# Register reads spread over ScalarE's pauses, rank products ahead of the last row transpositions, roots two tiles later, and side copies at other steps in a four-stage conditional sequence kernel

## Chip, cores, metric

One core of one Trainium2 chip. The metric is the device time of one execution in microseconds (us). TensorE is PE in the profile, its weight loads are PEld; VectorE is DVE, ScalarE is ACT, GpSimd is POOL, SyncE is SP. A name with a q (ACTq, SPq) is the engine's queue: register reads, branches and the issue of transfers.

## The reference

The input x has 64 samples of 32 tokens of 128 numbers. Four layers run one after the other.

```python
# L0: two Gram-Schmidt bases of 32 columns, a gated low-rank response
U_o, V_o = gram_schmidt(U), gram_schmidt(V)
basis = U_o @ V_o.T
h1 = relu(x.mean(axis=1) @ gate_w1.T + gate_b1)
strength = sigmoid(h1 @ gate_w2.T + gate_b2) * sigmoid(safety_score[:, None])
x = x + strength[:, None, :] * (x @ basis @ basis.T[:, :R] @ resp_w.T + resp_b + safety_bias)
# L1: layer norm, norm over tokens, style per subject, two of eight experts per token
h = layernorm(x) * ln_g + ln_b
h = (h - h.mean(1)) * rsqrt(h.var(1) + 1e-08)
gamma, beta = split(style(subj_emb[subject_ids]))
h = h * (softplus(gamma) + 1e-08) + beta
gates, idx = top_k(softmax(h @ router_w), 2)
x = x + sum over the two experts e of gates * (relu(h @ exp_w1[e] + exp_b1[e]) @ exp_w2[e] + exp_b2[e])
# L2: one of eight experts per sample, residual and layer norm
r = gelu(x @ Wi[e] + bi[e]) @ Wo[e] + bo[e] + x
x = (r - r.mean(-1)) * rsqrt(r.var(-1) + 1e-12) * gamma2[e] + beta2[e]
# L3: each four neighbours turned by the sample's theta and phi
x = stack([x0*ct + x1*st, -x0*st + x1*ct, x2*cp + x3*sp, -x2*sp + x3*cp])
```

## The kernel before

The 2048 rows of x form 16 tiles of 128. Samples are sorted by their second expert at the start, and every tile is gathered in that order. Each engine has one program, written out by hand in the order in which it runs; semaphores are the only ties between engines. An instruction that waits holds all that stands behind it on its engine.

**First stage (to about 68 us).** U and V go through Gram-Schmidt side by side, 32 columns in four panels of eight (`R`, `PK`). For each column VectorE subtracts and multiplies (L1153, L1160), ScalarE makes the norm, and TensorE replicates what the next panel needs. Between the columns TensorE and ScalarE do other work, placed by hand: `GS_XT` says at which column step TensorE transposes which tile of x, `GS_MLP` where the six steps of the small networks stand, `GS_RESP` where the four groups of the response are multiplied; `beside(i)` (L651) is ScalarE's list of copies by step. The sort of samples by expert (L1181 to L1183: less, place, perm) stands on VectorE ahead of the first panel's pivots (L1145); its result maps the gathers of x, which GpSimd issues.

**Second stage (to about 144 us).** Layer norm, token norm, style, then the router. VectorE turns logits into two one-hot choices (`both`, L1318). TensorE multiplies `both` by a triangle and by ones (L966, L967), the rank products: they count, for every token, how many stand ahead of it with the same expert. VectorE reads the totals (L1331) and computes places and expert blocks; ScalarE and GpSimd make token blocks (L765, L566, L568), TensorE turns them into a map. In the same time the rows of h are brought into DRAM: TensorE transposes four groups of four tiles (L962) into two PSUM banks in turn, ScalarE copies each group out (L741, `hrow`), SP stores it. From the third group on, TensorE has to wait for the copy that empties the bank.

ScalarE needs 40 numbers in registers for the second-expert stage: 22 row starts (`starts2`, from cst2) and 18 expert numbers (`expert2`, from bex2i). It reads them between Sin (L734) and the first row copy:

```python
starts2 = [act.value_load(cst2[0:1, j:j + 1], min_val=0, max_val=NT) for j in range(NB2)]
for j in range(RING, NB2):
    expert2.append(act.value_load(bex2i[0:1, j:j + 1], min_val=0, max_val=E - 1))
for g in range(GROUPS):
    act.wait_ge(hrow_ps, g + 1)
    act.activation(g128(hrow, g), ...)
```

**First experts (to about 221 us).** 39 blocks (`NB1`) of 128 rows of one expert each: GpSimd gathers the rows (L585), TensorE multiplies up (L1001) and down (L1021), ScalarE and VectorE apply relu, VectorE adds the bias (es, L1389), SP stores es to DRAM (L397, `store`). A run of products of ones (L863) stands ahead of the blocks on TensorE. In the last four steps SP first loads weights for the next stage (L403, `first_weights2`), then stores es.

**Second experts and output (to the end).** For each of 16 tiles GpSimd gathers the two expert rows per token (L598), VectorE combines them with x (L1412, L1414), TensorE transposes (L1043). 22 blocks (`NB2`) follow, each with the rows of four samples: up (L1001), Gelu on ScalarE (L796), down (L1068). VectorE measures mean and variance (`measure`, L1424 to L1432), GpSimd raises two tiles' variances to the power -1/2 (`power`, L580, the root), VectorE scales, rotates and adds (`scaled`, `rotated`, `turned`, L1443 to L1464). `power(m)` stands on GpSimd behind the gathers of tile 5 + 2m; `scaled(m)` on VectorE in step 2m + 3. A ring of four tiles (`RING`) holds what is measured and not yet scaled. The first 16 blocks go to the output over SP, one transfer per sample (L423, 64 in all, each behind a register read; slots that hold no sample issue a transfer that is skipped); the last six (`SCATTERED`) over GpSimd (L605). SP then waits for all of GpSimd's (L429).

## Time and profile before

| What | us |
|---|---|
| median of three runs | 325.92 |
| lowest and highest | 324.42, 326.5 |
| the profiled execution | 326.62 |
| its span | 324.9 |
| outside the span | 1.7 |
| mean granted TensorE clock, of 1 | 0.869 |

| Engine | busy us | share of the span |
|---|---|---|
| PE | 218.3 | 67% |
| PEld (beside PE) | 177.2 | 55% |
| DVE | 174.7 | 54% |
| POOL | 131.6 | 41% |
| ACT | 128.4 | 40% |

Times inside the profile count from the start of the span. A row of a timeline groups like neighbours: its start, how long they take together, and in brackets the idle time of the engine before the first of them with what ended it. "Issue" there is a time in which the engine waited for nothing that the profile shows: its queue was busy with register reads or issues. The chain of waits follows the last instruction back to what released it.

### The profile page before, as it was taken

The page shows a single profiled execution, that of the slowest core. Times are in us where ns is not written, and L with a number is a line of the kernel's source. Part 1 is how long each engine was busy: PE and PEld are TensorE (multiplying, and loading weights), DVE is VectorE, ACT ScalarE, POOL GpSimd, SP SyncE. Part 2 cuts the span into 40 slices and gives each one's busy share as a digit, 9 for nine tenths or more (in the row PEclk, how much of TensorE's full clock was granted, in tenths as well). Part 3 has the DMA queues.
Part 4 walks back from the last instruction along what each step waited for, and adds up shares of the span by engine and source line. Part 5 has one row for each costly group of instructions (what it writes and reads, how often), then busy time and mean ns, then how long its engine had stood idle before and what let it go on. Part 6 is the DMA issues. An engine that isn't in the chain of part 4 may idle for free.

```text
span 324.9 us, 6383 instructions
## 1 busy us (share of the span) xinstructions
PE 218.3 (67%) x1442; PEld 177.2 (55%) x1442; DVE 174.7 (54%) x677; ACT 128.4 (40%) x390; POOL 131.6 (41%) x202
## 2 busy tenths in 40 slices
PE   3674199872582005388999999998469578679900
PEld 2043174362252005257999999994158467569800
DVE  3963485378987007823555555550114565667850
ACT  1422053435612011614666666651027344257500
POOL 4577714004230100765544544400753665511280
PEclk9999999996595555589999999999698998999965
DMA  1111499333410004112455555534123433343010
GB/s 27 34 40 53 140 335 311 88 80 83 87 33 0 1 0 138 23 32 67 104 103 110 102 108 115 100 92 131 48 81 105 115 116 114 111 117 116 19 40 0
DMA packets 34023, 28.62 MB, mean 88 GB/s; under 512 B 7122, under 2 KB 26620, under 8 KB 33988
## 3 DMA queue, kind: packets, MB, share of 16 engines
q1 hardware_dynamic: 28420, 17.53, 21.9%
q0 software_dynamic: 2976, 5.97, 7.5%
q10 hardware_dynamic: 2592, 4.72, 4.9%
q8 instruction: 14, 0.23, 0.3%
q14 instruction: 21, 0.17, 0.2%
HBM read 23.54 MB, written 5.05 MB: 88 GB/s over the span
## 4 chain that ended last, share of the span: by engine, by line
PE 45%; DVE 18%; issue 8%; POOL 6%; ACTq 5%; DMA 5%; ACT 4%; another core or an unknown queue 3%; SPq 2%; POOLq 0%; DVEq 0%
PE bank L1001 15%; PE bank L1021 10%; PE bank L1068 5%; ACTq L736 3%; PE bank L863 3%; DMA big<-expert_rows,sloti 3%; PE bank L906 2%; ACTq L738 2%; POOL ohp L566 2%; DMA expert_rows<-es 1%; DVE panels L1160 1%; DVE x1r L1250 1%; PE bank L997 1%; POOL out_dram L605 1%
## 5 line engine op out<-in xcount | busy, mean ns | idle before, releaser
L585 POOL DMA_INDIRECT hg<-h_rows,map x39 | 36.9, 947 | 36.4 <-PE bank L997 30.6
L1021 PE MATMUL bank<-w,hid 128*128 x312 | 41.6, 276 | 0.6 <-issue 0.4
L1001 PE MATMUL bank<-hgT,ws 128*128 128x128 f32 x312 | 41.3, 275 | 0.7 <-DVE hgT L1371 0.7
L598 POOL DMA_INDIRECT big<-expert_rows,sloti x32 | 31.1, 973 | 26.2 <-DMA expert_rows<-es 17.3
L1021 PEld LDWEIGHTS bank<-w,hid 128*128 128x128 f32 x312 | 37.9, 192 | 1.3 <-issue 1.1
L1001 PEld LDWEIGHTS bank<-hgT,ws 128*128 128x128 f32 x312 | 37.9, 192 | 0.9 <-DVE hgT L1371 0.9
L751 ACT ACTIVATE hid<-bank,bh 128x128 f32<-128x128 f32 x78 | 24.3, 363 | 33.2 <-PE bank L1001 21.4
L1379 DVE TENSOR_SCALAR hid<-bank,bh 128x128 f32<-128x128 f32 x78 | 23.7, 346 | 21.8 <-PE bank L1001 19.2
L796 ACT ACTIVATE hid<-bank,bh 128x128 f32<-128x128 f32 x88 | 25.2, 373 | 20.3 <-PE bank L1001 10.1
L863 PE MATMUL bank<-ones 128*128 128x512 bf16 x80 | 28.3, 491 | 5.5 <-ACT trs L628 3.5
L1001 PE MATMUL bank<-big,ws 128*128 x176 | 26.3, 296 | 5.4 <-issue 2.8
L1001 PEld LDWEIGHTS bank<-big,ws 128*128 128x128 f32 x176 | 22.7, 202 | 8.6 <-issue 8.0
L1068 PE MATMUL bank<-wo,hid 128*128 x176 | 25.1, 289 | 2.4 <-ACT hid L796 2.4
L761 ACT ACTIVATE ws<-w 128x512 f32 x39 | 24.6, 630 | 3.3 <-ACT boT L771 0.7
L1068 PEld LDWEIGHTS bank<-wo,hid 128*128 128x128 f32 x176 | 22.9, 203 | 3.1 <-issue 3.0
L580 POOL TENSOR_TENSOR rs<-ve,mhalf 128x2 f32<-128x2 f32 x11 | 8.0, 727 | 31.8 <-DVE ve L1429 31.8
L863 PEld LDWEIGHTS bank<-ones 128*128 128x128 bf16 x80 | 10.1, 134 | 19.8 <-issue 7.9
L1412 DVE SCALAR_TENSOR_TENSOR big<-big,gates,x1r 128x128 f32<-128x128 f32 x16 | 5.6, 351 | 24.6 <-DMA big<-expert_rows,sloti 24.6
L698 ACT ACTIVATE gsn<-panels 128x1 f32<-128x1 f32 x32 | 6.4, 201 | 31.2 <-DVE panels L1145 20.0
L479 POOL DMA_INDIRECT big<-in_x_dram,mapx x16 | 15.6, 974 | 7.4 <-issue 4.4
L962 PE MATMUL bank<-ident,big 128*128 128x128 f32 x16 | 3.9, 426 | 21.2 <-ACT big L741 21.2
L1389 DVE TENSOR_TENSOR es<-bank,b2blk 128x128 f32<-128x128 f32 x39 | 11.3, 291 | 12.6 <-PE bank L1021 12.6
(323 smaller groups left out, 391.2 us busy)
## 6 DMA issues: line engine op xcount, KB each, us to landing
ws<-in_L_cond_Wi_dram ACTq DMA_DIRECT2D x18, 256.0 KB
b2blk<-in_L_cond_exp_b_dram SPq DMA_DIRECT2D x39, 64.0 KB
expert_rows<-es SPq DMA_DIRECT2D x39, 64.0 KB
w<-in_L_cond_exp_w_dram SPq DMA_DIRECT2D x1, 2048.0 KB, 14.4
gb<-in_L_cond_gamma_dram SPq DMA_DIRECT2D x22, 64.0 KB, 2.8
gb<-in_L_cond_beta_dram SPq DMA_DIRECT2D x22, 64.0 KB, 3.1
h_rows<-big SPq DMA_DIRECT2D x4, 256.0 KB, 2.2
ws<-in_L_cond_Wi_dram SPq DMA_DIRECT2D x4, 256.0 KB
```

Of the source, the lines that this page charges most:

```text
L479: pool.indirect_dma_start(out=X[:, i, :], out_offset=None, in_=x.rearrange("s t d -> (s t) d"), in_offset=bass.IndirectOffsetOnAxis(ap=map ...
L585: pool.indirect_dma_start(out=hg[:, b % RING, :], out_offset=None, in_=hdram, in_offset=bass.IndirectOffsetOnAxis(ap=map1[:, b:b + 1], axi ...
L598: pool.indirect_dma_start(out=yg[:, i, k, :], out_offset=None, in_=edram, in_offset=bass.IndirectOffsetOnAxis(ap=sloti[:, i, k:k + 1], axi ...
L751: last = act.activation(hid[:, u, c, :], ps[2 + u][:, c * P:(c + 1) * P], ACT.Relu, bias=bh1[:, c, b:b + 1])
L761: act.activation(ws[:, r, :], row_of(w1, e), ACT.Copy).then_inc(w1_ready, 1)
L796: last = act.activation(hid[:, u, c, :], ps[2 + 2 * (c // 2) + u][:, c % 2 * P:(c % 2 + 1) * P], ACT.Gelu, bias=bh2[:, c, j:j + 1])
L863: mm(ps[bank][:], ones[:], ones[:].unsqueeze(1).to_broadcast([P, 4, P]), start=True, stop=True)
L1001: last = mm(ps[2 + 2 * (c // 2) + u][:, c % 2 * P:(c % 2 + 1) * P], ws[:, w, c * P:(c + 1) * P], rows, start=True, stop=True)
L1021: last = mm(ps[6 + u][:, 0:D], hid[:, u, c, :], w2[:, bass.ds(e, 1), c, :], start=(c == 0), stop=(c == FC - 1))
L1068: last = mm(ps[6 + u][:, 0:D], hid[:, u, c, :], wo[:, bass.ds(e, 1), c, :], start=False, stop=(c == FC - 1))
L1379: last = dve.tensor_scalar(hid[:, u, c, :], ps[4 + u][:, (c - FC // 2) * P:(c - FC // 2 + 1) * P], bh1[:, c, b:b + 1], 0.0, ALU.add, ALU.max)
L1389: dve.tensor_tensor(es[:, r % RING, :], ps[6 + u][:, 0:D], b2blk[:, r % RING, :], ALU.add).then_inc(es_ready, 1)
```

## The change

It has six parts, and no instruction is added or taken out on TensorE, VectorE or ScalarE; the names of lines shift by up to 11.

1. ScalarE's 40 register reads leave the place ahead of the row copies. Ten of expert2 stand behind the copies, the other eight and six of starts2 ahead of the first hidden block, sixteen of starts2 behind Gelu's table.
2. The rank products stand ahead of the fourth group of row transpositions.
3. The three operations of the sort stand behind the first column's products.
4. Tiles 13 to 15 of x, two steps of the small networks, the last response group and several ScalarE copies get other steps; three copies (graw, gabs, betaT) move behind the exponential of zs, with a semaphore `abs_ready`; the last product of the fold goes to PSUM bank 4.
5. SP stores es ahead of the weights of the next stage, and the last two of these weights come behind all stores.
6. The ring of measured tiles is eight long (`RN`); roots stand behind the gathers of tile 7 + 2m, scaling in step 2m + 5.

```diff
+RN = 8
...
-        GS_XT = (8, 9, 10, 11, 12, 13, 14, 16, 17, 18, 19, 20, 21, 22, 24, 25)
-        GS_MLP = (13, 18, 20, 22, 27, 29)
-        GS_RESP = (24, 26, 28, 30)
+        GS_XT = (8, 9, 10, 11, 12, 13, 14, 16, 17, 18, 19, 20, 21, 21, 22, 22)
+        GS_MLP = (13, 18, 20, 22, 25, 27)
+        GS_RESP = (24, 26, 28, 29)
...
             def step1(b, r):
-                if b >= NB1 - RING:
+                store(b, r)
+                if NB1 - RING <= b < NB1 - 2:
                     first_weights2(b)
-                store(b, r)
...
             blocks(NB1, step1)
+            first_weights2(NB1 - 2)
+            first_weights2(NB1 - 1)
...
-                if m >= RING // 2:
-                    pool.wait_ge(n_yb, m - RING // 2 + 1)
+                if m >= RN // 2:
+                    pool.wait_ge(n_yb, m - RN // 2 + 1)
...
                 gather_y(i)
-                if i >= 5 and i % 2 == 1:
-                    power((i - 5) // 2)
-            for m in range((TILES - 4) // 2, NB2 // 2):
+                if i >= 7 and i % 2 == 1:
+                    power((i - 7) // 2)
+            for m in range((TILES - 6) // 2, NB2 // 2):
...
             act.activation(zexp[:], zs[:], ACT.Exp, scale=-1.0).then_inc(z_exp, 1)
+            act.activation(graw[:], ps[5][:, 0:NS], ACT.Identity, bias=col[:, c_sg:c_sg + 1])
+            act.activation(gabs[:], ps[5][:, 0:NS], ACT.Abs, bias=col[:, c_sg:c_sg + 1]).then_inc(abs_ready, 1)
+            act.activation(betaT[:], ps[5][:, NS:2 * NS], ACT.Identity, bias=col[:, c_sbt:c_sbt + 1])
+            act.wait_ge(abs_ready, 1)
...
-            act.wait_ge(cst2_ready, 1)
-            starts2 = [act.value_load(cst2[0:1, j:j + 1], min_val=0, max_val=NT) for j in range(NB2)]
-            for j in range(RING, NB2):
-                expert2.append(act.value_load(bex2i[0:1, j:j + 1], min_val=0, max_val=E - 1))
             for g in range(GROUPS):
...
+            for j in range(RING, RING + 10):
+                expert2.append(act.value_load(bex2i[0:1, j:j + 1], min_val=0, max_val=E - 1))
...
             for b in range(RING - 1):
                 weights1(b, b)
+            for j in range(RING + 10, NB2):
+                expert2.append(act.value_load(bex2i[0:1, j:j + 1], min_val=0, max_val=E - 1))
+            act.wait_ge(cst2_ready, 1)
+            starts2 = [act.value_load(cst2[0:1, j:j + 1], min_val=0, max_val=NT) for j in range(6)]
             blocks(NB1, hidden)
...
             act.activation(gelu0, mhalf[:], ACT.Gelu)
+            for j in range(6, NB2):
+                starts2.append(act.value_load(cst2[0:1, j:j + 1], min_val=0, max_val=NT))
...
+            rows_of_h(0)
+            rows_of_h(1)
+            rows_of_h(2)
             pe.wait_ge(onehots, 1)
             mm(ps[3][:, 0:P], tri[:], both[:].rearrange("p i e -> p (i e)"), start=True, stop=True)
             mm(ps[3][:, P:2 * P], ones[:], both[:].rearrange("p i e -> p (i e)"), start=True, stop=True).then_inc(rank_ps, 1)
+            rows_of_h(3)
...
-            dve.wait_ge(key_ready, 1)
-            link(dve.tensor_scalar(less[:], keyrow[:], key[:], None, ALU.is_lt))
-            link(dve.tensor_reduce(place[:], less[:], AX.X, ALU.add))
-            dve.tensor_scalar(perm[:], io64[:], place[:], None, ALU.is_equal).then_inc(perm_ready, 1)
             pivots(0)
...
                 products(p, k)
+                if i == 0:
+                    dve.wait_ge(key_ready, 1)
+                    link(dve.tensor_scalar(less[:], keyrow[:], key[:], None, ALU.is_lt))
...
-            for j in range(NB2 + 2):
+            for j in range(NB2 + 4):
...
-                if j >= 3 and j % 2:
-                    scaled((j - 3) // 2)
-                    rotated((j - 3) // 2)
-                    turned((j - 3) // 2)
+                if j >= 5 and j % 2:
+                    scaled((j - 5) // 2)
+                    rotated((j - 5) // 2)
+                    turned((j - 5) // 2)
```

The instructions' order shows the moves; a number behind an x says how often a row is repeated. First ScalarE in the second stage before: Sin (trig), the reads (cst, bex2i), the row copies (big<-bank), the token blocks (tokb), then weights and the first hidden block (hid).

```order
L734 ACTIVATE trig<-angw 64x4
L736 TENSOR_LOAD cst
L736 ISA x2
...
L738 TENSOR_LOAD bex2i
L738 ISA x2
L741 ACTIVATE big<-bank 128x512 x4
L765 ACTIVATE tokb<-eqb 128x2x39 x16
...
L761 ACTIVATE ws<-w 128x512
L751 ACTIVATE hid<-bank,bh 128x128 x2
```

And ScalarE at the same place in the changed kernel.

```order
L735 ACTIVATE trig<-angw 64x4
L738 ACTIVATE big<-bank 128x512 x4
L741 TENSOR_LOAD bex2i
L741 ISA x2
...
L764 ACTIVATE tokb<-eqb 128x2x39 x16
...
L760 ACTIVATE ws<-w 128x512
L777 TENSOR_LOAD bex2i
...
L779 TENSOR_LOAD cst
L779 ISA x2
L750 ACTIVATE hid<-bank,bh 128x128 x2
```

The four row copies moved ahead of every read; reads now stand behind them and between the weight copies and the first hidden block. TensorE in the same stage before: logits (rout), row transpositions (ident,big), rank products (both).

```order
L955 MATMUL bank<-rout,big 128x8 x4
L962 MATMUL bank<-ident,big 128x128 x16
L966 MATMUL bank<-both,tri 128x128
L967 MATMUL bank<-both,ones 128x128
L974 MATMUL bank<-bexp,brow 128x39 x4
```

And TensorE there in the changed kernel.

```order
L968 MATMUL bank<-ident,big 128x128 x12
L975 MATMUL bank<-both,tri 128x128
L976 MATMUL bank<-both,ones 128x128
L968 MATMUL bank<-ident,big 128x128 x4
L984 MATMUL bank<-bexp,brow 128x39 x4
```

The rank products moved ahead of the last four of the sixteen transpositions. The last place is GpSimd in the second-expert stage, before: gathers of expert rows, roots (rs), and at the end the output rows.

```order
L589 MEMSET big 128x128
L598 DMA big<-expert_rows,sloti 128x128 x12
L580 TENSOR_TENSOR rs<-ve,mhalf 128x2
L598 DMA big<-expert_rows,sloti 128x128 x4
...
L580 TENSOR_TENSOR rs<-ve,mhalf 128x2 x5
L605 DMA out_dram<-w,map 2048x128 x2
L580 TENSOR_TENSOR rs<-ve,mhalf 128x2
L605 DMA out_dram<-w,map 2048x128 x4
```

And GpSimd there in the changed kernel.

```order
L592 MEMSET big 128x128
L601 DMA big<-expert_rows,sloti 128x128 x16
L583 TENSOR_TENSOR rs<-ve,mhalf 128x2
L601 DMA big<-expert_rows,sloti 128x128 x4
...
L583 TENSOR_TENSOR rs<-ve,mhalf 128x2 x6
L608 DMA out_dram<-w,map 2048x128 x2
L583 TENSOR_TENSOR rs<-ve,mhalf 128x2
L608 DMA out_dram<-w,map 2048x128 x4
```

Sixteen gathers stand ahead of the first root instead of twelve, and six roots behind the last gather instead of five.

## Rows read from the trace of the kernel before

**Rows 1.** Page, part 4: shares of the chain that ended last, by engine
```profile
PE 45%; DVE 18%; issue 8%; POOL 6%; ACTq 5%; DMA 5%; ACT 4%; another core or an unknown queue 3%; SPq 2%; POOLq 0%; DVEq 0%
```

**Rows 2.** Windows: stretch, us, engines' busy us, PE clock, DMA share, GB/s
```profile
98.00:123.30 25.30, 4.07 (x19) 3.33 (x18) 5.96 (x29) 3.68 (x7) 1.82 (x4) 0.50 0.06 18
...
144.00:221.00 77.00, 75.46 (x662) 74.17 (x662) 42.25 (x155) 48.32 (x116) 34.06 (x37) 1.00 0.49 102
```

**Rows 3.** Timeline of ACT, 97 to 140: start, length, instruction, [idle before <-releaser]
```profile
100.39 0.21 ACT L734 ACTIVATE trig<-angw 64x4 f32<-64x4 f32 x1
120.45 1.08 ACT L741 ACTIVATE big<-bank 128x512 f32<-128x512 f32 x2 [19.85 <-issue]
```

**Rows 4.** Source L736: ns min/median/max, first and last start
```profile
L736 ACTq TENSOR_LOAD <-cst x22: 271/274/472, 98.8 to 110.4; - x22
```

**Rows 5.** Timeline of DVE, 97 to 146
```profile
103.61 0.29 DVE L1318 TENSOR_TENSOR both<-o 128x128 bf16<-128x128 f32 x1
...
104.91 0.14 DVE L1326 TENSOR_SCALAR trig<-trig 64x1 f32<-64x1 f32 x1
123.31 0.29 DVE L1331 COPY tot<-bank 128x128 f32<-128x128 f32 x1 [18.27 <-PE bank L967]
```

**Rows 6.** Timeline of ACT, 130 to 147
```profile
131.21 2.63 ACT L765 ACTIVATE tokb<-eqb 128x78 bf16<-128x78 bf16 x16 [7.51 <-DVE eqb L1354]
...
145.21 0.62 ACT L751 ACTIVATE hid<-bank,bh 128x128 f32<-128x128 f32 x2 [8.40 <-issue]
```

**Rows 7.** Timeline of ACT, 218 to 234
```profile
232.47 0.28 ACT L784 ACTIVATE big<-bank 128x128 f32<-128x128 f32 x1 [11.54 <-issue]
```

**Rows 8.** Timeline of POOL, 97 to 146
```profile
105.12 1.82 POOL L561 TENSOR_TENSOR trigs<-trig,oh 64x176 f32<-64x176 f32 x4 [10.36 <-DVE trig L1326]
```

**Rows 9.** Timeline of DVE, 6 to 12
```profile
6.88 0.25 DVE L1181 TENSOR_SCALAR less<-keyrow,key 64x64 f32<-64x64 f32 x1 [2.12 <-POOL keyrow L464]
...
7.68 0.41 DVE L1145 COPY panels<-bank 128x256 f32<-128x256 f32 x1
```

**Rows 10.** Timeline of DVE, 213 to 229
```profile
220.80 0.29 DVE L1389 TENSOR_TENSOR es<-bank,b2blk 128x128 f32<-128x128 f32 x1 [0.82 <-PE bank L1021]
```

**Rows 11.** Chain of waits, 218 to 237: start us, us, what
```profile
221.67 4.75 DMA expert_rows<-es
```

**Rows 12.** Page, part 6: DMA issues, KB each, median us to landing
```profile
h_rows<-big SPq DMA_DIRECT2D x4, 256.0 KB, 2.2
ws<-in_L_cond_Wi_dram SPq DMA_DIRECT2D x4, 256.0 KB
```

**Rows 13.** Timeline of POOL, 226 to 286
```profile
227.24 0.95 POOL L598 DMA_INDIRECT big<-expert_rows,sloti  x1 [17.32 <-DMA expert_rows<-es]
...
262.41 0.71 POOL L580 TENSOR_TENSOR rs<-ve,mhalf 128x2 f32<-128x2 f32 x1 [1.84 <-DVE ve L1429]
...
270.05 0.72 POOL L580 TENSOR_TENSOR rs<-ve,mhalf 128x2 f32<-128x2 f32 x1 [1.85 <-DVE ve L1429]
...
282.52 0.95 POOL L598 DMA_INDIRECT big<-expert_rows,sloti  x1 [0.30 <-issue]
```

**Rows 14.** Timeline of DVE, 300 to 325
```profile
305.54 0.60 DVE L1443 SCALAR_TENSOR_TENSOR big<-big,rs,gb 128x128 f32<-128x128 f32 x2
...
309.09 0.60 DVE L1443 SCALAR_TENSOR_TENSOR big<-big,rs,gb 128x128 f32<-128x128 f32 x2
```

**Rows 15.** Timeline of SP's queue, 256 to 290 and 290 to 325
```profile
256.94 33.29 SPq L423 DMA_DIRECT2D out_dram<-w  x36
...
289.91 21.95 SPq L423 DMA_DIRECT2D out_dram<-w  x29
```

**Rows 16.** Waits of SP's queue: us in total, times, longest
```profile
SPq L423 <- DVE w L1464: 36.5, 3, 34.4
...
SPq L429 <- DMA out_dram<-w,map: 6.3, 1, 6.3
```

**Rows 17.** Timeline of DVE, 253 to 254
```profile
253.30 0.35 DVE L1412 SCALAR_TENSOR_TENSOR big<-big,gates,x1r 128x128 f32<-128x128 f32 x1 [3.18 <-DMA big<-expert_rows,sloti]
```

59 lines of the change are left out of this document (28 added, 31 removed).

## The prediction

> **What bounds the kernel now.** I read the chain of waits first. It is a relay, not one full engine: PE has 45% of it, DVE 18%, "issue" 8% and ScalarE's queue, which does nothing here but read registers and issue transfers, 5% [rows 1]. So the question for each part of the change is which relay leg it shortens, and I looked at the timeline of the engines on that leg.
>
> The largest leg with no arithmetic is 98.00 to 123.30: 25.3 us in which TensorE works 4.07 us and VectorE 5.96 us [rows 2]. ScalarE's own rows show why: Sin ends at 100.60, then ScalarE is idle for 19.85 us "on issue" until the first copies of h's rows at 120.45 [rows 3]. The first 22 of the reads begin between 98.8 and 110.4 [rows 4], one each 11.6/21 = 0.55 us; all 40 fill the time to 120.45, (120.45 - 98.8)/40 = 0.54 us a read. TensorE waits with it, because the third group of transpositions reuses a bank that the first copy must empty, and VectorE, which had the one-hot choices ("both") ready at 103.90, waits 18.27 us for the rank products that stand behind the last transposition [rows 5].
>
> The first-expert blocks (144 to 221) keep TensorE 75.46 of 77.00 us busy at a granted clock of 1.00 [rows 2]. No part touches them. The second-expert stage is again a relay: gathers on GpSimd, combine on VectorE, blocks on TensorE, roots on GpSimd, back to the gathers.
>
> **The change part by part** (all against the profiled execution: 326.62 us, 324.9 of them span; the median of the runs shown is 0.7 lower).
>
> *Reads and rank products, -18.2 us.* The reads leave the stretch ahead of the row copies, which then start at about 100.6. Two copies of 0.6 us free the banks, the third transposition group runs while VectorE is still choosing, and the rank products wait only for "both" at 103.90. They take about 0.1 us each. But VectorE, in its own order, finishes the trig copies (to 105.05, [rows 5]) before it reads the totals, so the totals move from 123.31 to about 105.07: 18.24 us. Moving the products ahead of the fourth group is worth little once the copies are early; at most one group, 1 us.
>
> Now the reads' new places. Ten of them, 10 x 0.54 = 5.4 us, follow the four copies. TensorE delivers the last group after the rank products at about 105, its copy ends near 106, and the reads near 111.5. What waits behind them is ScalarE's copies of the token blocks, released today 131.21 - 123.31 = 7.9 us after the totals [rows 5, 6], so at about 113: 1.5 us to spare. Fourteen, 7.6 us, stand between the three weight copies and the first hidden block, where ScalarE is idle 8.40 us today [rows 6]: 0.8 us to spare. Without that cover they cost up to 7.6. Sixteen, 8.7 us, follow Gelu's table, where 11.54 us are idle [rows 7]. I cost all 40 at nothing, with +3 as upper bound for the first two places together.
>
> The trace has 0.54 us a read, with its address arithmetic [rows 4]. The Trainium skill (DMA: Bandwidth & Descriptors, section "Latency and other measured facts") puts the floor of a tensor load at about 600 ns; by it fourteen would fill 8.4 us, the whole pause, and the sum would change by nothing or some tenths.
>
> One meeting is new. GpSimd's trig products run from 105.12 for 1.82 us in four operations [rows 8], beside an idle VectorE today; after the change VectorE's rank chain starts in the same moment. The trace has no such pair at this place, so the price is between 0 and 1.82 us. I take 0, since one of the four is 0.46 us and the chain's later operations meet none, and leave 1.8 in the range. The Trainium skill (SBUF — State Buffer, section "Terms") says that the two share a port pair, locked for a whole instruction, and that the loser blocks; by that rule the gain is 16.4 instead of 18.2.
>
> *Perm behind the first products, -0.8 us.* Today VectorE waits 2.12 us for the key row, sorts from 6.88 on, and only then copies the first panel at 7.68 [rows 9]. Afterwards the panel copy and its products fill that wait, and the sort's 0.80 us run beside them: the panel comes 0.8 earlier, while mapx and the gathers of x move by about as much or nothing. Bounds 0 and -1.
>
> *Side copies and tables, 0.* TensorE multiplies the same number of times in panels 2 and 3, and is the chain there; work is taken from the end of panel 3 and put ahead of it. The copies behind the exponential delay ScalarE by three small operations; the new wait there (abs_ready) is on ScalarE's own last copy, and only the style gains stand behind it, which are needed after the fold. Two releases there are called "unknown queue", so I keep +-3 for it.
>
> *First-stage stores, -2.0 us.* The last es is ready at 221.09 [rows 10]; SP issues its store at 221.67 [rows 11], because the fourth of its weight loads stands ahead of it. GpSimd's first expert gather waits 17.32 us for that landing and starts at 227.24 [rows 13]. Stores first means 221.67 - 221.13 = 0.5 us earlier for certain. More may come from the landing: the last store takes 4.75 us [rows 11], where the stores of h's rows take 2.2, and four weight loads of 256 KB go through the same queue beside it [rows 12]; two of them now follow. So the bounds are -0.5 and -(0.5 + 4.75 - 2.2) = -3.05; I take -2.0, a little past the middle, since two of the four loads still go ahead. The two moved loads come about a microsecond later on SP's queue, for the third and fourth blocks of the next stage, which wait for the gathers from 227.24 on in any case [rows 13].
>
> *Roots two tiles later, -7.3 us.* Today GpSimd stops after 12 gathers, waits for the first variance, and from then on four gathers and a root take (270.05 - 262.41) = 7.64 us [rows 13]. A gather needs 0.95 + 0.30 [rows 13], so four and a root of 0.72 could take about 5.9: the other 1.8 us is waiting. With the root two tiles later, 16 gathers go out unbroken and four groups of 5.9 follow, so the last gather ends at about 271 instead of 283.47: 12.4 us less. VectorE's part gives some back: the tail's scale and rotation of each pair come one pair of measures later (305.54 to 309.09, 3.55 us, [rows 14]). GpSimd's rows would end 12.4 - 3.55 = 8.9 us earlier.
>
> But SP's output is next. It issues 64 stores from 256.94 to 311.54, waiting only 36.5 - 34.4 = 2.1 us of it after the first [rows 15, 16]. Half of that I put to each half: 35 issues from 256.94 to 289.91, while gathers run most of the time, come to (32.97 - 1.0)/35 = 0.91 us each, the 28 behind them to (21.63 - 1.1)/28 = 0.73. The first one waits for the first pair turned, which is now two steps later; those steps no longer contain the 3.18 us wait for a gather [rows 17], so I take 2.4 us later: 259.3. Thirteen issues at 0.91 to 271, fifty at 0.73, then 0.3 for the last issue and a landing of 2.5 give 310.3. Today the last landing, GpSimd's rows, is at 311.86 + 6.3 = 318.2 [rows 15, 16]. That is -7.9 if SP bounds, -8.9 if it doesn't; I take -7.3 for what collides. At 0.83 us, its mean over the whole stage, SP lands at 314.6, -3.6; at 0.91 throughout, 319.4, a loss of 1.
>
> Sum: 18.2 + 0.8 + 0 + 2.0 + 7.3 = 28.3; 326.6 - 28.3 = 298.3 profiled, 297.6 for the median.
>
> **The rivals.**
> 1. *SP's output eats the last part.* Its issue rate stays 0.83 to 0.9 and the last part gives 0 to 3.6: 302 to 305.6. For: SP is busy there from end to end today [rows 15, 16]. Against: its issues do get faster when the gathers end.
> 2. *More than the sum.* SP keeps pace, the store landing shrinks by 2.9 and the "unknown" waits shorten: 290 to 294. For: those waits are 3% of the chain [rows 1], 9 us. Against: nothing in the change aims at them.
> 3. *The reads come back.* ScalarE reaches the block stage late, by up to 3 us: about 300.6. It starts where the slack of 0.8 or 1.5 us is used up. Against: each fits by the rows.
> 4. *Rank products still wait.* If a transposition group waits for the copies as now, 18.2 goes: 316. Against: the copies come first in ScalarE's order.
> 5. *Slower: the clock.* TensorE's clock is 0.50 in the leg that shrinks [rows 2] and 1.00 in the blocks. Were the clock to stay at its lower level into the blocks, each of the 39 blocks, 77.00/39 = 1.97 us, would take up to twice as long: +77 us for all, and the change is lost from 28.3/1.97 = 14 blocks on. For: less time separates the earlier products from the blocks. Against: the warm-up products ahead of the blocks stay, and TensorE pauses less than before.
>
> **How the numbers follow.** Forecast (294 to 301): 0.62. Rival 1: 0.17. Rival 2: 0.13. Rival 3: 0.04 (inside the range). Rival 4 and smaller losses: 0.02. Rival 5: 0.02. The range 291 to 305 leaves out the far ends of rivals 2 and 4 and all of 5. A change of 1% is 3.3 us, about what can be told here: only rival 5 is slower, and a result within 1% needs the gain of the reads to fail and another part with it: faster 0.96, same 0.02, slower 0.02.
>
> **What would show it.** ScalarE's row copies at 100 to 106 and no idle time of 20 us there; VectorE's totals near 105; block stage starting near 125; the last es store ahead of the last weight loads and a gather wait about 2 us shorter; 16 gathers before the first root and about 6 us from root to root; SP's issues the last to land. It is wrong if ScalarE is idle "on issue" ahead of the token copies or the first hidden block, if SP's issues stay at 0.85 us or more, or if the last stage is shorter by less than 4 us.

## The result, and the profile after

The change made the kernel faster, but by less than half of what was forecast: 312.6 us (median of ten runs, 309.34 to 314.15) against 325.55 us for the kernel before beside it. The ratio is 0.9583 with a 95% interval of [0.9546, 0.9619]: 4.2% faster, 13 us, where 28 were forecast, and outside the range of 291 to 305. The profiled execution took 314.27 us, 312.5 of it span; it is a slow one, 1.6% above the fastest, but its first Gelu in the last stage comes as late in a fast execution of x6 (19.9 us, stage 105.5 us instead of 106.9), a kernel with the same last stage.

The relay is still what bounds it. Page, part 4, of the kernel after, shares of the chain by engine, as [rows 1] for before:

```profile
PE 55%; DVE 18%; issue 10%; POOL 6%; ACT 3%; DMA 3%; another core or an unknown queue 2%; POOLq 0%; ACTq 0%; SPq 0%; DVEq 0%
```

ScalarE's queue is gone from the chain (5% before), so the reads are off the path. "issue" is larger: one piece of it, 9.37 us from 217.38 on, is the wait of TensorE in the last stage that is shown below.

**The leg of the reads.** Timeline of ScalarE in the kernel after (start, length, instruction, idle before it and what ended it), as [rows 3] and [rows 6]:

```profile
98.01 0.20 ACT L735 ACTIVATE trig<-angw 64x4 f32<-64x4 f32 x1
98.12 1.05 ACT L738 ACTIVATE big<-bank 128x512 f32<-128x512 f32 x2
...
111.06 2.63 ACT L764 ACTIVATE tokb<-eqb 128x78 bf16<-128x78 bf16 x16 [7.60 <-DVE eqb L1365]
...
125.08 0.63 ACT L750 ACTIVATE hid<-bank,bh 128x128 f32<-128x128 f32 x2 [8.14 <-issue]
```

The row copies follow Sin at once, where 19.85 us of idle stood. The token blocks still wait for VectorE and not for the ten reads ahead of them. The pause ahead of the first hidden block is 8.14 us against 8.40, and the last of the fourteen reads starts at 123.2, so they fit into it. VectorE, as [rows 5]:

```profile
101.23 0.29 DVE L1329 TENSOR_TENSOR both<-o 128x128 bf16<-128x128 f32 x1
...
102.53 0.14 DVE L1337 TENSOR_SCALAR trig<-trig 64x1 f32<-64x1 f32 x1
102.59 0.27 DVE L1342 COPY tot<-bank 128x128 f32<-128x128 f32 x1
```

The totals follow the trig copies without a gap: the wait of 18.27 us is gone.

**The blocks.** Windows of the kernel after (us, busy time of each engine, PE clock, DMA share, GB/s), from the router's maximum to the totals and from the first es to the last, as [rows 2]:

```profile
95.74:102.59 6.85, 3.88 (x18) 2.92 (x17) 5.89 (x30) 3.36 (x6) 0.00 (x0) 0.50 0.38 115
130.47:203.16 72.69, 72.03 (x627) 71.71 (x627) 40.95 (x150) 46.59 (x112) 30.20 (x33) 0.98 0.53 102
```

The clock is 0.98 in the blocks: the slower rival (a clock that stays at its lower level) did not happen.

**The stores.** The last es on VectorE, SP's queue, and a piece of the chain, of the kernel after, as [rows 10, 11]:

```profile
202.87 0.29 DVE L1400 TENSOR_TENSOR es<-bank,b2blk 128x128 f32<-128x128 f32 x1 [0.82 <-PE bank L1031]
```
```profile
202.08 1.44 SPq L398 DMA_DIRECT2D expert_rows<-es  x2
204.27 1.68 SPq L404 DMA_DIRECT2D ws<-in_L_cond_Wi_dram  x2
```
```profile
203.19 1.53 DMA expert_rows<-es
205.55 0.95 POOL big L601
```

The last es ends at 203.16, its store is the last step on the path and lands in 1.53 us instead of 4.75; the two moved loads stand behind it.

**The last stage.** GpSimd, ScalarE and TensorE in the kernel after, three timelines:

```profile
205.55 0.95 POOL L601 DMA_INDIRECT big<-expert_rows,sloti  x1 [13.54 <-DMA expert_rows<-es]
206.81 0.95 POOL L601 DMA_INDIRECT big<-expert_rows,sloti  x1 [0.31 <-issue]
...
224.31 0.95 POOL L601 DMA_INDIRECT big<-expert_rows,sloti  x1 [0.30 <-issue]
232.96 0.74 POOL L583 TENSOR_TENSOR rs<-ve,mhalf 128x2 f32<-128x2 f32 x1 [7.70 <-DVE ve L1440]
```
```profile
210.63 0.28 ACT L787 ACTIVATE big<-bank 128x128 f32<-128x128 f32 x1 [7.62 <-issue]
...
225.46 0.37 ACT L799 ACTIVATE hid<-bank,bh 128x128 f32<-128x128 f32 x1 [11.47 <-issue]
```
```profile
213.47 1.15 PE L1011 MATMUL bank<-big,ws 128*128 x8 [0.31 <-issue]
...
226.74 2.07 PE L1078 MATMUL bank<-wo,hid 128*128 x8 [9.37 <-issue]
```

The reader is to see one coincidence. The products that the first Gelu reads end at 213.47 + 1.15 = 214.62, and TensorE goes on to the next block's at 216.00. Gelu (L799) begins at 225.46: 10.8 us later, for no reason that the profile names ("issue"). ScalarE's queue is not busy with the sixteen reads then, as the last of them starts at 209.1. The sixteenth gather of GpSimd's unbroken row ends at 224.31 + 0.95 = 225.26, 0.2 us before. TensorE's down products, behind that Gelu, show 9.37 us of "issue". What GpSimd saved by not stopping, the first Gelu lost; the experiments test whether the one causes the other.

Here is the span cut at the same events of the traces (starts on the timelines, the last es and the last Gelu by their ends):

```
                                      before   after   difference  forecast
start to router's maximum              98.12   95.74      -2.4       -0.8 (and 0 +- 3)
router's maximum to totals             25.19    6.85     -18.3      -18.2
totals to first es                     26.82   27.88      +1.1        0
first es to end of last es             70.96   72.69      +1.7        0
last es to first y gather               6.15    2.39      -3.8       -2.0
first y gather to end of span          97.7   106.9       +9.3       -7.3
   of it: to the first Gelu            13.1    19.9       +6.8
          first Gelu to last Gelu      66.5    65.7       -0.8
          last Gelu to the end         18.0    21.4       +3.4       +3.55
```

The six differences add up to 12.4 us, which is the difference of the two spans (324.9 and 312.5). One row is wrong in sign and by 16.6 us.

### The profile page after: what moved, and what is told of

Same layout as the page of the kernel before. It is cut to its first block, busy times and chain, and to the rows that moved or that the text cites. A ratio compares the mean times of both kernels' runs of the same rounds, so it can differ in the third digit from the quotient of the medians.

```text
span 312.5 us, 6376 instructions
## 1 busy us (share of the span) xinstructions
PE 219.6 (70%) x1442; PEld 180.9 (58%) x1442; DVE 175.1 (56%) x677; ACT 128.5 (41%) x390; POOL 131.5 (42%) x202
## 4 chain that ended last, share of the span: by engine, by line
PE 55%; DVE 18%; issue 10%; POOL 6%; ACT 3%; DMA 3%; another core or an unknown queue 2%; POOLq 0%; ACTq 0%; SPq 0%; DVEq 0%
PE bank L1011 19%; PE bank L1031 12%; PE bank L1078 7%; PE bank L912 2%; PE bank L868 2%; POOL ohp L569 2%; POOL big L601 2%; PE bank L1007 2%; PE bank L830 1%; PE bank L1075 1%; DVE x1r L1261 1%; PE bank L874 1%; DVE bst L1266 1%; PE bank L961 1%
## 5 line engine op out<-in xcount | busy, mean ns | idle before, releaser
L1031 PE MATMUL bank<-w,hid 128*128 x312 | 42.3, 280 | 2.3 <-ACT hid L750 2.3
L1011 PE MATMUL bank<-hgT,ws 128*128 128x128 f32 x312 | 42.1, 279 | 0.0
L1031 PEld LDWEIGHTS bank<-w,hid 128*128 128x128 f32 x312 | 38.8, 196 | 2.8 <-issue 2.6
L1011 PEld LDWEIGHTS bank<-hgT,ws 128*128 128x128 f32 x312 | 38.7, 195 | 0.1
L799 ACT ACTIVATE hid<-bank,bh 128x128 f32<-128x128 f32 x88 | 25.2, 370 | 27.3 <-issue 15.5
L868 PE MATMUL bank<-ones 128*128 128x512 bf16 x80 | 27.6, 481 | 4.6 <-ACT trs L631 3.5
L1011 PE MATMUL bank<-big,ws 128*128 x176 | 27.1, 301 | 4.5 <-issue 3.0
L1078 PEld LDWEIGHTS bank<-wo,hid 128*128 128x128 f32 x176 | 23.3, 206 | 11.6 <-issue 11.5
L1011 PEld LDWEIGHTS bank<-big,ws 128*128 128x128 f32 x176 | 23.4, 207 | 7.9 <-issue 7.2
L1435 DVE BATCH_NORM_STATS2 st<-bank 128x6 f32<-128x128 f32 x22 | 6.5, 297 | 33.4 <-PE bank L1078 28.9
L1400 DVE TENSOR_TENSOR es<-bank,b2blk 128x128 f32<-128x128 f32 x39 | 11.4, 292 | 12.3 <-PE bank L1031 12.3
L1170 DVE SCALAR_TENSOR_TENSOR panels<-gsw,gsr,panels 128x25 f32<-128x25 f32 (+47 forms) x59 | 16.0, 271 | 2.0
```

What stands on the lines that cost most here:

```text
L799: last = act.activation(hid[:, u, c, :], ps[2 + 2 * (c // 2) + u][:, c % 2 * P:(c % 2 + 1) * P], ACT.Gelu, bias=bh2[:, c, j:j + 1])
L868: mm(ps[bank][:], ones[:], ones[:].unsqueeze(1).to_broadcast([P, 4, P]), start=True, stop=True)
L1011: last = mm(ps[2 + 2 * (c // 2) + u][:, c % 2 * P:(c % 2 + 1) * P], ws[:, w, c * P:(c + 1) * P], rows, start=True, stop=True)
L1031: last = mm(ps[6 + u][:, 0:D], hid[:, u, c, :], w2[:, bass.ds(e, 1), c, :], start=(c == 0), stop=(c == FC - 1))
L1078: last = mm(ps[6 + u][:, 0:D], hid[:, u, c, :], wo[:, bass.ds(e, 1), c, :], start=False, stop=(c == FC - 1))
L1170: return dve.scalar_tensor_tensor(to[:, rows, c:R], gsw[:, rows, c:R], gsr[:, i % 2:i % 2 + 1], pan[p][:, rows, c:R], ALU.mult, ALU.subtra ...
```

## The experiments

Each ratio is against the kernel before on the same chip, with its 95% interval. "Stage" is the time from the first y gather to the end of the span, "first Gelu" counts from that gather, "hold" is the lateness of TensorE's results that the kernel after shows. Executions of one kernel differ by up to 5 us (the kernel after: 309.34 to 314.15), so a step is judged by its own stage.

**x1, the roots at their old place.** The kernel after with this undone:

```diff
-RN = 8
+RN = 4
...
-                if i >= 7 and i % 2 == 1:
-                    power((i - 7) // 2)
+                if i >= 5 and i % 2 == 1:
+                    power((i - 5) // 2)
...
```
(the loop of roots behind it and the tail's steps on VectorE, 5 to 3, move likewise.)

> The changed kernel with the roots where they were before: ring of four, root behind the gathers of tile 5 + 2m, scaling in step 2m + 3; all other parts of the change stay. Theory A (a row of gathers that GpSimd issues without a pause holds TensorE's completions back): the first row of gathers is 12 long again, so the first Gelu comes about 13 us after the first gather as before, not 19.9 us, and the tail is one pair (3.5 us) shorter: about 303 us, 9 less than the changed kernel. Theory B (the first Gelu waits for something else that is new, as the 16 register reads behind Gelu's table or the later weight loads): the first Gelu still comes 19 us after the first gather, and only the tail's 3.5 us come back: about 309 us. Theory C (my forecast, the roots' place saves waiting on GpSimd): 5 us or more slower than the changed kernel.

Measured: 303.71 us, ratio 0.9373 [0.9316, 0.9429]; first Gelu 16.8, last Gelu to end 18.0, stage 101.5. Without the late roots the change is better than with them. The time is what theory A gave, but not by its step: the first Gelu stays well above the 13 that it expected.

**x9, late roots alone,** in the kernel before (the same edit the other way).

> The kernel before with the late roots alone (ring of eight, root behind the gathers of tile 7 + 2m, scaling in step 2m + 5). Theory A: the first row of gathers grows from 12 to 16, the first Gelu comes 5 to 7 us later and the tail is 3.5 us longer: 8 to 11 us slower than before, about 1.03 of it. Forecast: 7.3 us faster, 0.978.

Measured: 333.69 us, ratio 1.0259 [1.0195, 1.0322]; stage 106.4 against 97.7. The part that was forecast to gain 7.3 us costs 8.6 by itself. Here the hold looks different. Timeline of ScalarE in x9:

```profile
239.86 0.37 ACT L797 ACTIVATE hid<-bank,bh 128x128 f32<-128x128 f32 x1 [4.13 <-remote]
...
248.40 0.37 ACT L797 ACTIVATE hid<-bank,bh 128x128 f32<-128x128 f32 x1 [6.54 <-remote]
```

GpSimd's row of 16 runs from 226.09 to 245.80: the first Gelu gets through in the middle of it, and the second is held.

**x2, one pause in the row.**

```diff
             for i in range(TILES):
+                if i == 4:
+                    pool.wait_ge(hid2_sb, 1)
                 gather_y(i)
```

> The changed kernel, with one added wait: GpSimd issues eight gathers (tiles 0 to 3) and then waits for the first Gelu block before it goes on. Theory A: the first Gelu comes about 11 to 13 us after the first gather instead of 19.9, and the whole is 2 to 7 us shorter than the changed kernel, though the gathers end later. Theory B: the first Gelu comes as late as now, the other gathers start only then, and the whole is 8 us or more longer than the changed kernel. Theory C: 5 us or more longer, as the gathers end later.

Measured: 307.76 us, ratio 0.9497 [0.9442, 0.9553]; first Gelu 11.4, stage 105.2. GpSimd, then ScalarE, in x2:

```profile
209.51 0.95 POOL L601 DMA_INDIRECT big<-expert_rows,sloti  x1 [0.30 <-issue]
213.57 0.94 POOL L601 DMA_INDIRECT big<-expert_rows,sloti  x1 [3.11 <-ACT hid L801]
```
```profile
212.16 0.37 ACT L801 ACTIVATE hid<-bank,bh 128x128 f32<-128x128 f32 x1 [3.11 <-remote]
```

The only edit is a wait on GpSimd, and ScalarE's first Gelu comes 8.5 us earlier. So it waited for GpSimd's row, not for the sixteen reads or the weight loads, which are as they were. The stage gains only 1.7: the next twelve gathers go out without a wait, with one root between them, and the fourth block's Gelu is held until 27.7 us behind the first gather.

**x3, a pause for every tile.**

```diff
+                if i >= 4:
+                    pool.wait_ge(hid2_sb, i - 3)
                 gather_y(i)
```

> The changed kernel, with GpSimd waiting, ahead of the two gathers of each tile i from 4 on, for the Gelu of block i - 4. Theory A: no long row of gathers is left, TensorE's completions come at once, and the stage from the first gather to the last Gelu shortens by 10 us or more: about 300 us. Theory B: no gain, the first Gelu late. Theory C: every gather is later than now, so the whole is 5 to 15 us longer.

Measured: 301.06 us, ratio 0.9315 [0.9254, 0.9376]; first Gelu 11.4, stage 98.5. This version is faster than the kernel after and the kernel before, by making GpSimd wait.

**x4, no gathers in the last stage.** SP issues 32 plain copies of the same size instead of the 32 y gathers. They bring neighbouring rows, as the choice of rows by token is left out.

```diff
+            for r in range(RING):
+                sp.wait_ge(es_stored[r], 16 * len(range(r, NB1, RING)))
+            for i in range(TILES):
+                if i >= RING:
+                    sp.wait_ge(yg_ready[i % RING], 32 * (i // RING))
+                for k in range(2):
+                    sp.dma_start(yg[:, i, k, :], edram[(2 * i + k) * P:(2 * i + k + 1) * P, :]).then_inc(yg_ready[i % RING], 16)
...
-                gather_y(i)
```

> The changed kernel with the 32 gathers of expert rows replaced by 32 plain copies of 128 neighbouring rows each, issued by SP ahead of its outputs; the gather by token is left out, so the rows are the wrong ones. Theory A: without gathers on GpSimd TensorE's completions come at once, the first Gelu within 8 us of the first copy's landing, no block of the stage waits without a releaser, and the time is 285 to 295 us. Theory B: the first Gelu still comes about 11 us after its products. Theory C: about 290 to 300 us, since GpSimd has only roots left, but then already because data come earlier, with the first Gelu unchanged.

Measured: 289.48 us, ratio 0.8937 [0.8889, 0.8986]; first Gelu 7.7, stage 85.7, both counted from SP's first copy. ScalarE, GpSimd, VectorE and TensorE in x4:

```profile
208.94 0.28 ACT L794 ACTIVATE big<-bank 128x128 f32<-128x128 f32 x1 [2.28 <-PE bank L1060]
...
209.84 0.37 ACT L806 ACTIVATE hid<-bank,bh 128x128 f32<-128x128 f32 x1 [0.33 <-PE bank L1018]
```
```profile
225.26 0.69 POOL L591 TENSOR_TENSOR rs<-ve,mhalf 128x2 f32<-128x2 f32 x1 [4.12 <-DVE ve L1447]
...
247.54 0.69 POOL L591 TENSOR_TENSOR rs<-ve,mhalf 128x2 f32<-128x2 f32 x1 [7.32 <-DVE ve L1447]
```
```profile
227.57 0.35 DVE L1432 SCALAR_TENSOR_TENSOR x<-big,gates 128x128 f32<-128x128 f32 x1
...
231.90 0.30 DVE L1442 BATCH_NORM_STATS2 st<-bank 128x6 f32<-128x128 f32 x1 [2.52 <-PE bank L1085]
```
```profile
227.98 0.33 PE L1060 MATMUL bank<-ident,x 128*128 128x128 f32 x1 [1.13 <-DVE x L1432]
228.83 1.15 PE L1018 MATMUL bank<-big,ws 128*128 x8 [0.53 <-ACT big L794]
...
230.05 1.82 PE L1085 MATMUL bank<-wo,hid 128*128 x8
```

Two things stand here. Gelu now has a named releaser, TensorE's product, 0.33 us after ScalarE is free: no hold without gathers. And GpSimd, with nothing to do but roots, still takes 225.3 to 247.5 for three pairs, 7.4 us a pair (the two pairs before, in which VectorE does not scale and rotate yet, take 4.8 each). VectorE and TensorE wait for each other: TensorE transposes a tile as soon as VectorE has combined it (227.98), and behind that transposition stand, in TensorE's order, the up products of the next block and the down products whose end, 231.87, VectorE's next measure waits for. The pace in the middle of the stage is that loop's and not GpSimd's.

**y4, half of the gathers;** SP copies as many neighbouring rows for the other half (so the bytes are the same, but those rows are not the routed ones).

```diff
+                sp.dma_start(yg[:, i, 1, :], edram[(2 * i + 1) * P:(2 * i + 2) * P, :]).then_inc(yh_ready[i % RING], 16)
...
-                for k in range(2):
+                for k in range(1):
```

> The kernel after with one of the two gathers of every tile replaced by a plain copy that SP issues, so that those rows are not the routed ones (half of the last stage's gathers are left out; the output differs). Theory A (each gather that GpSimd issues without a pause holds TensorE's completions back; 16 stand ahead of the first Gelu in the kernel after, none in the one with plain copies alone): 8 stand ahead of the first root, the first Gelu comes 10 to 15 us behind the first gather, between 7.7 without gathers and 19.9 with all, and the stage takes 90 to 98 us: 294 to 302 us. If the hold came only from the tensor traffic of the rows (the same bytes move here), it stays at 19 to 20 and about 106 us: 312 us.

Measured: 297.82 us, ratio 0.9162 [0.9101, 0.9222]; first Gelu 12.0 with a row of eight, stage 93.6, between x4 and the kernel after. It is GpSimd's gathers that count, not the bytes.

**x5 and x11, other pacing.** x5 is x3 with the roots at their old place; x11 lets five tiles out ahead (tile i from 5 on waits for block i-4).

> Paced gathers (as in the run with the wait for the Gelu of block i - 4) and, beside them, the roots at their old place, two tiles earlier. Theory A: the pacing's gain stays, and the tail is one pair of measures shorter (about 3.5 us) than in the paced run with late roots: about 298 us, 0.92 of the kernel before. Theory C (the roots' distance of its own gives something once gathers are paced): no faster than the paced run, 301 us or more.

> The changed kernel with a looser pacing than in the first paced run: the gathers of tile i from 5 on wait for the Gelu of block i - 5, so that ten gathers go out ahead of the first wait instead of eight. Theory A: the first Gelu comes about 2 us later after the first gather than the 11.4 us of the first paced run, and the whole is 1 to 3 us longer than that run (0.935 to 0.94 of before). Rival (the gain came from the order of roots and gathers later on, not from the first row's length): the same as the first paced run or faster, 0.932 or less.

Measured: x5 303.38 us, ratio 0.9315 [0.9237, 0.9394], first Gelu 11.5, stage 97.2: beside x3's 0.9315 and 98.5 the place of the roots is worth nothing once the row is broken. x11 307.85 us, ratio 0.9411 [0.9298, 0.9523], first Gelu 14.3, stage 102.4.

**z1 and z2, a shorter row.** The same wait one tile earlier, six gathers ahead, with the roots late (z1) and old (z2).

```diff
-                if i >= 4:
-                    pool.wait_ge(hid2_sb, i - 3)
+                if i >= 3:
+                    pool.wait_ge(hid2_sb, i - 2)
```

> The paced kernel with the wait one tile earlier: gathers of tile i from 3 on wait for the hidden block i-2, so that six gathers stand ahead of the first Gelu instead of eight. If the first Gelu follows the number of gathers in the first row (7.7 us behind the first gather without any, 11.4 to 12.0 with eight, 16 to 17 with twelve, 19.9 with sixteen), it comes at 9.5 to 10.5; the stage takes 95 to 98 us and the time is 298 to 300 us. If the shorter lead instead makes VectorE wait for rows in the later tiles, the stage is 99 to 103 us and the time 302 to 306 us.

> The same wait with the roots at their old place (two tiles earlier): the tail behind the last Gelu is 18.0 instead of 21.3 us. If the roots' early place costs nothing once the gathers are paced, the stage is 1 to 3 us shorter than with late roots, 296 to 299 us; if GpSimd's wait for the first variance then stops its gathers (as it did in the paced kernel with old roots, 97.2 us against 98.5), they are within 1 to 2 us of each other.

Measured: z1 312.86 us, ratio 0.9688 [0.9627, 0.975]; z2 310.13 us, ratio 0.9619 [0.9543, 0.9696]. The first Gelu comes at 9.2 in both, earlier still, but the stage takes 108.3 and 106.0, worse than either case expected. A gather of GpSimd in z1:

```profile
220.17 0.95 POOL L601 DMA_INDIRECT big<-expert_rows,sloti  x1 [3.52 <-ACT hid L801]
```

And VectorE's waits in z1 from 198 to 270 us (in total, times, longest):

```profile
DVE big L1425 <- DMA big<-expert_rows,sloti: 24.3, 13, 6.3
```

Now the gathers are late: VectorE waits 24.3 us for them, where it waits 16.1 in x3, and the roots of the middle come 8.3 to 9.4 us apart. Of six, eight, ten and sixteen ahead, eight has the shortest stage; its time is clear of that of six and sixteen, while its interval overlaps that of ten.

**x8 and y2, the stores.** x8 is the kernel after with SP's old order, y2 the kernel before with the new one. y2's edit (x8's is the reverse):

```diff
-                if b >= NB1 - RING:
+                store(b, r)
+                if NB1 - RING <= b < NB1 - 2:
                     first_weights2(b)
-                store(b, r)
...
+            first_weights2(NB1 - 2)
+            first_weights2(NB1 - 1)
```

> The changed kernel with SP's old order at the end of the first experts: each weight load ahead of the store of es. By the difference of the two traces the last store then lands about 5 us after the last es instead of 1.5, and the first gather of expert rows starts 6 us after it instead of 2.4: about 3.5 us more than the changed kernel (0.969 of before). By my forecast: 2 us more. If the landing varies from run to run for other reasons: no difference.

> The kernel before with SP's new order of the stores and weight loads alone. By the kernel after, the first y gather comes 2.4 us behind the last es instead of 6.15: 3.7 us less, and if nothing answers to it the last stage stays at 97.7 us and the time is about 322 us. Theory S (an earlier, unbroken row of gathers holds TensorE back as much as it gains): first Gelu 16 to 17 us behind the first gather instead of 13.1, stage 101 to 102 us, 325 us in all, no gain.

Measured: x8 314.56 us, ratio 0.968 [0.9608, 0.9753], the first y gather 6.17 us behind the last es. y2 326.74 us, ratio 1.0068 [1.0038, 1.0098], the gather 2.39 behind, first Gelu 16.3, stage 101.1. Alone, the new order brings the gathers 3.8 us forward and gives 3.4 back in the stage; the time is the same within 1%. In x8 the first Gelu came at 12.4, in a row of sixteen, and the second 9.9 us after it (8.5 in x9).

**x10 and y1, the reads.** x10 is the kernel before with the reads and the rank products of the kernel after; y1 is x1 with the last sixteen reads one behind each hidden block.

```diff
-            for j in range(6, NB2):
-                starts2.append(act.value_load(cst2[0:1, j:j + 1], min_val=0, max_val=NT))
...
+                if j + 6 < NB2:
+                    starts2.append(act.value_load(cst2[0:1, j + 6:j + 7], min_val=0, max_val=NT))
```

> The kernel before with the spread register reads and the moved rank products alone. Forecast for this part: 18.2 us faster, 0.944 of before. Theory A adds that nothing in this part is lost to the gathers that was not lost before, but for the 2 us at the start of the first experts: 16 to 18 us faster, 0.944 to 0.951. If the changed kernel's gain of this stage came from other parts (the sort, the tables): under 14 us.

> The kernel with the roots at their old place, but the last sixteen register reads taken one at a time, each behind a hidden block of the last stage, instead of all sixteen behind Gelu's table. Theory R (the sixteen reads, 8.7 us on ScalarE, are why the last stage took 4 us longer there than in the kernel before: 101.5 us from the first y gather to the end against 97.7): the first Gelu comes about 13 us behind the first gather instead of 16.8, the stage takes 97.5 to 98.5 us, about 300 us in all. Theory S (the stage is longer because GpSimd's row of twelve gathers starts at once, or because it meets TensorE otherwise): first Gelu 16 to 17 us behind the first gather, stage 101 to 102 us, 303.5 us in all.

Measured: x10 311.36 us, ratio 0.9538 [0.9453, 0.9624]; totals 6.85 us behind the router's maximum; first Gelu 16.9, stage 102.4. That is 13.8 us faster, less than either 18.2 or 16 to 18: the leg of the reads gives its 18.3 us, but the last stage takes 4.7 us more than before, so something is lost to the gathers here too. y1 308.88 us, ratio 0.9534 [0.9465, 0.9602]; first Gelu 17.1, stage 101.0 against 101.5 in x1, so the sixteen reads do not make the stage longer. (y1 is slower than x1 in stages that both share: the router's maximum comes 2.9 us later and the blocks take 72.69 against 70.92.)

**y3, the paced kernel with y1's reads.**

> The paced kernel (gathers of tile i from 4 on wait for the hidden block i-3) with the last sixteen reads taken one behind each hidden block. Theory R (the reads cost something there): first Gelu about 2 to 4 us earlier than 11.4 behind the first gather, about 298 us. Theory S (the gathers set the first Gelu, the reads lie beside them): first Gelu 11.4, stage 98 to 99 us, 301 us, within 1 us of the paced kernel; each read stands between two Gelus, so it may also cost up to some tenths each.

Measured: 305.74 us, ratio 0.9431 [0.9376, 0.9486]; first Gelu 11.5, stage 98.8 against 11.4 and 98.5 in x3. The same answer: the reads lie beside other work. (The time is longer than the expected 301, but in the profiled runs 2.5 of the 2.8 us between the two arise ahead of this stage.)

**x6, the rank products back behind the last transpositions.**

> The changed kernel with the rank products behind the fourth group of row transpositions again; the register reads stay spread. If the reads' move carries the gain of this stage, as I forecast: VectorE's totals come 0 to 1 us later than in the changed kernel, and the time is the same within 1 us (0.958 of before). If the products' move carries it: totals late by 5 us or more, and 318 us or more.

Measured: 314.18 us, ratio 0.9692 [0.9596, 0.9789]; totals 6.86 us behind the router's maximum, against 6.85. The new place of the products gives nothing in this leg once the copies are early; the ratio is above the 0.9583 of the kernel after, with intervals that overlap.

**x7 and x12, the gathers of x at the start.** x7 replaces the 16 x gathers by plain copies of neighbouring rows that SP issues, so the order of samples is left out; x12 is x3 with x's gathers paced too (tile i from 4 on waits until i + 3 pivots are done).

> The changed kernel with the 16 gathers of x at the start replaced by plain copies of neighbouring rows, issued by SP behind the same wait for the sort; the gather by sample order is left out, so later stages see another order of samples. Theory A: the two waits of the first stage without a releaser (5.3 and 1.5 us on the chain of the changed kernel) are gone, TensorE's semaphores come within 0.1 us of its products' ends there, and the router's maximum on VectorE comes 5 to 9 us earlier than the 95.7 us of the changed kernel. Rival (those waits come from transfers in general, or from TensorE's side work): they stay, and the time moves by less than 2 us.

> The first paced run (gathers of tile i wait for the Gelu of block i - 4) with the gathers of x at the start paced as well: the gather of tile i from 4 on waits for the pivot of column i + 2. Theory A: shorter rows of gathers beside Gram-Schmidt, so part of the 7 us of waits without a releaser there goes: VectorE's router maximum 2 to 5 us earlier than in the first paced run, 0.915 to 0.925 of before. If the number of gathers counts and not their rows: no gain, 0.93 or more.

Measured: x7 302.75 us, ratio 0.9321 [0.9239, 0.9402]; the router's maximum at 87.32 instead of 95.74, 8.4 us earlier; up to there its chain of waits has no piece without a releaser. x12 303.14 us, ratio 0.9318 [0.927, 0.9367], maximum at 92.61 against 93.71 in x3: no gain. The first stage loses time beside gathers too, but this pacing does not get it back, and no run shows that it is the same hold.

Put together, first Gelu behind the first gather, by the number of gathers in the unbroken row, in the kernels with the new order of the stores and in x10:

```
gathers in a row      0     6      8                       10     12            16
row ends, us          -     7.2    9.7                     12.2   14.7          19.7
first Gelu, us        7.7   9.2    11.4..12.0              14.3   16.3..17.1    19.9..21.2
kernels               x4    z1,z2  x2,x3,x5,x12,y3,y4      x11    x1,y1,y2,x10  after,x6,x7
```

The products that the first Gelu reads end 9.0 to 9.2 us behind the first gather in all of these with gathers, whatever the row (y4: 8.1, x10: 10.3). A row of six ends before that, and Gelu follows its products at once. From eight on Gelu waits for the row and comes 0.2 to 2.4 us behind its end. In before, x8 and x9 the first Gelu gets through earlier (13.1, 12.4, 13.8), 1.1 to 3.8 us behind its products, but the second is held in all three, until 2.1 to 2.6 us behind the row's end. So the kernel before had the hold already, with a row of twelve.

## Why the prediction was right in one half and wrong in the other

**Reads and rank products, -18.2: right.** 18.3 us by the table, by the steps named: copies at once behind Sin, totals right behind the trig copies. x10, with this part alone, gives the same. The 1 us at most for the products' new place is nothing (x6). All 40 reads are hidden, as costed: the first two pauses by the rows of ScalarE above, the last by y1 and y3. The sixteen reads start from 200.9 to 209.1, 8.2/15 = 0.55 us each, the 0.54 of the prediction. The Trainium skill's floor of about 600 ns for a tensor load (DMA: Bandwidth & Descriptors, section "Latency and other measured facts") is slightly above what this trace shows.

**The meeting of VectorE and GpSimd, 0 in the sum and up to 1.82 in the range: 0.57.** GpSimd's trig products take 1.99 us beside VectorE instead of 1.82 alone. Three of VectorE's operations beside them grow, from 0.42, 0.29 and 0.17 us to 0.61, 0.40 and 0.47; each of the three reads two tensors, while the one that reads a single tensor (nb) stays at 0.29. From the totals to eqb, the operation that releases the token blocks, VectorE needs 6.97 us (109.56 - 102.59; the same in x3 and x7) instead of 6.40 (129.71 - 123.31). By the rule of a locked port pair (the Trainium skill, SBUF — State Buffer, section "Terms") up to 1.82 would have gone, by estimate; the trace shows a delay, of a third of that. The way from the totals to the first es is longer by 0.4 us (z2: 27.23) to 1.1 (after: 27.88) than the 26.82 of before.

**Perm, -0.8; side copies, 0 +- 3.** Together -2.4, inside what was given; no run parts the two. Nor is the gain clear of scatter: in the profiled runs the router's maximum comes at 94.7 to 98.1 us with the old first stage (x10, y2, x9, before) and at 93.2 to 96.7 with the new one.

**The blocks, 0.** +1.7 in the profiled run. Kernels whose code up to there is the same (x1 to x5, x11, y1, y3, z1, z2) show either 70.9 to 71.1 or 72.6 to 72.7 us in their profiled runs, so it is not put down to the change.

**Stores, -2.0: the step right, its size beyond the bound, its worth wrong.** The gather comes 3.8 us earlier, more than -3.05, as the landing shrank to 1.53 us, below the 2.2 that was taken for its floor. But alone it is worth nothing (y2): what GpSimd gains at the start, the first Gelu waits longer.

**Roots two tiles later, -7.3: this is the step that failed.** It assumed that the pace of the stage is GpSimd's, so that a gather's end 12.4 us earlier brings everything forward. The stage became 9.3 us longer, which the prediction had named as a sign of being wrong ("shorter by less than 4 us"). Four of its parts can be checked.

- "Four groups of 5.9 follow, so the last gather ends 12.4 us less": it ended 55.6 us behind the first one against 56.2, and the roots with gathers between them came 6.1, 7.6, 8.6 and 7.6 us apart. From the first Gelu to the last the stage takes 65.7 us against 66.5. With no gathers at all it takes 59.2 (269.08 - 209.84 in x4), and three middle pairs still take 7.4 us each; with gathers and a broken row the late roots are worth nothing (x3 against x5). GpSimd's "wait for ve" in [rows 13] was a symptom: it waited for the loop of VectorE and TensorE, and to let it run ahead takes nothing from that loop.
- "16 gathers go out unbroken" was right, and was the harm. The first Gelu came 6.8 us later. The profile of before carried the sign: 13.1 us between the first gather and the first Gelu, of which 9.2 suffice with gathers (z1) and 7.7 without (x4).
- SP's first output, "2.4 us later", comes 43.3 us behind the first gather (248.87 - 205.55) instead of 29.7 (256.94 - 227.24): 13.6 us later.
- The price at the end, 3.55 us, was right: 3.4.

6.8 - 0.8 + 3.4 = 9.4 us is the stage's whole loss of 9.3, within rounding.

**SP's output: the split right, no part of the loss.** It was forecast to take 0.91 us an issue beside gathers and 0.73 behind them, and rival 1 had it stay at 0.83 or more. SP's queue in the kernel after, while GpSimd's gathers run and behind them, as [rows 15], and its waits, as [rows 16]:

```profile
248.87 11.63 SPq L426 DMA_DIRECT2D out_dram<-w  x12
...
261.96 40.08 SPq L426 DMA_DIRECT2D out_dram<-w  x52
```
```profile
SPq L426 <- DVE w L1475: 3.2, 3, 2.1
```

2.1 us of the waits lie in the first stretch and 1.1 in the second. So the issues take (261.96 - 248.87 - 2.1)/12 = 0.92 us beside gathers and (40.08 - 1.1)/52 = 0.75 behind them, close to the forecast. Over all it is 0.78. In x4, where no gathers run, they take 0.76 (64 in 53.21 us, 4.6 of it waiting). That only twelve issues fall beside the gathers, and from a later start, makes the first figure a weak one. SP cost nothing here: its last issue ends at 302.04, GpSimd's own last rows go out at 303.66, and SP then waits 3.7 us for them. So rival 1 did not occur. Of rival 2 only the shorter landing came (by 3.2 us), and rivals 3, 4 and 5 did not occur.

What stays open: why the first Gelu gets through ahead of the row's end in before, x8 and x9, and not in x10, though all four have the old order of the stores. x10's longer stage (102.4 us) fits its first Gelu, which is held to 2.2 us behind its row of twelve as in x1, y1 and y2. And the runs show that a row of gathers delays what TensorE's results release, not what in the chip couples the two.

## What to carry to other kernels

A wait on an engine is worth removing only if the others wait for that engine: before costing it as a gain, find the loop that sets the pace, or take the engine's work out for one run (x4) and see what pace is left. Do not let GpSimd issue indirect gathers in long rows while TensorE and ScalarE pass short results to each other: here eight ahead and then two for each tile taken up gave 6.9% over the kernel before, sixteen ahead 4.2%, and six ahead, too few, 3.1%. Forty register reads ahead of one copy cost 18 us here, nearly all of the 21.6 us that they took, and nothing in pauses that other engines set.

## What the runs showed of the hardware that was not expected

- A row of indirect gathers on GpSimd delays the work that TensorE's finished products release on ScalarE until about the end of the row. The products end 9.0 to 9.2 us behind the first gather; with six gathers in a row Gelu follows them at 9.2, with eight at 11.4 to 11.5 (x2, x3, x5, x12, y3), with sixteen at 19.9 and more. Plain copies of as many bytes by SP do not delay it (x4: products 7.6, Gelu 7.7).
- The start of the kernel pays for it too. In the chain of the kernel after two pieces have no named releaser while the x gathers run (10.63 to 33.43) or just behind them:

```profile
27.55 5.26 another core or an unknown queue
...
34.16 1.49 another core or an unknown queue
```

  With plain copies (x7) the router's maximum comes 8.4 us earlier.
- The last store's landing fell from 4.75 us (4.76 in x8) to 1.53 us (1.54 in x3, but 3.10 in x1) with the new order, in which two weight loads of 256 KB stand behind it on SP's queue.
- VectorE's small operations beside four of GpSimd's took up to 0.30 us longer each, 0.57 us in all, and GpSimd's four 0.17.
